# The temperature stage of a transformer kernel: transposed maxima and a constant block in the shift, 512-column score matmuls, one reduction for two folds

## The diff under test

- The maxima of each unit are transposed by TensorE right after they are made (`turn`), into bank 6 or 7, and ScalarE copies 64 rows of the result to `topT`, where the next stage reads them too. The 16 transposes and four copies after the loop go.
- The shift is two matmuls of 32 rows by 512 columns: the transposed maxima against `minus_one`, a block with -1 at each head's place, instead of two matmuls of 128 rows by 512 columns.
- The scores of a unit are two matmuls of 32 rows by 512 columns instead of eight by 128.
- Three pairs of banks rotate instead of four, since two banks take the transposes. `tops` gets a tile of its own for each unit.
- GpSimd writes both folds of a unit into one tile (three rotate), and VectorE sums them with one instruction over 2 x 8 x 64 elements a row instead of two over 8 x 64.
- After the loop, two of the three products that make the features are issued before the wait for the variance, and `minus_one` is made ahead of the loop.

The hunk that only renames signals is left out.

```diff
@@ -1689,13 +1689,12 @@
     with ExitStack() as tmp:
         def sb(nm, shape, dt=FP):
             return tmp.enter_context(nc.sbuf_tensor("t_" + nm, shape, dt))
-        minus = sb("minus_ident", [P, P])
         e = [sb(f"e{u}", [P, UH, S]) for u in range(2)]
         e2 = [K.xn[:, u * UH:(u + 1) * UH, :] for u in range(2)]
 
-        zf = [sb(f"zf{u}", [P, UH, S // 2]) for u in range(2)]
-        zf2 = [K.xnT[:, m * CT:(m + 1) * CT].rearrange("p (h k) -> p h k", h=UH) for m in range(4)]
-        z, z2, var = sb("z", [P, NH]), sb("z2", [P, NH]), sb("var", [P, NH])
+        halves = [sb(f"halves{m}", [P, 2, UH, S // 2]) for m in range(3)]
+        zz, var = sb("zz", [P, 2, NH]), sb("var", [P, NH])
+        z, z2 = zz[:, 0, :], zz[:, 1, :]
         sel = sb("sel", [P, 3, 3])
         qk, spread = sb("qk", [P, B]), sb("spread_t", [P, B, H])
         feats, h1, h2 = sb("feats_t", [3, NH]), sb("h1_t", [64, NH]), sb("h2_t", [64, NH])
@@ -1703,25 +1702,32 @@
         of_head = sb("of_head", [P, B, 2, 4, 4])
         own_row = K.ident[:, :].rearrange("p (j r) -> p j r", r=ROWS)[:, :, 0:4]
 
-        def scores_of(m):
-            return K.ps[:, 2 * m:2 * m + 2, :].rearrange("p a (h k) -> p (a h) k", k=S)
-
-        def at(tile, n):
-            return tile[:, n * UH:(n + 1) * UH]
+        def pair(n):
+
+            return 2 * (n % 3)
+
+        def scores_of(n):
+            return K.ps[:, pair(n):pair(n) + 2, :].rearrange("p a (h k) -> p (a h) k", k=S)
 
         def tops(n):
 
-            return K.tops[:, n // 2, 2 * (n % 2):2 * (n % 2) + 2, 0:4]
+            return K.tops[:, n, 2 * (n % 2):2 * (n % 2) + 2, 0:4]
+
+        def topT(n):
+
+            rows = slice(64 * (n % 2), 64 * (n % 2) + 64)
+            return K.topT[rows, n // 2 * S:(n // 2 + 1) * S], K.bank[6 + n % 2][rows, 0:S]
+
+        def bank3(i):
+            return K.bank[i][0:3, 0:NH].rearrange("p (b j m) -> p b j m", j=4, m=4)
 
         def bank4(i):
             return K.bank[i][:, 0:NH].rearrange("p (b j m) -> p b j m", j=4, m=4)
 
-        def by_unit(eng, step, lag, arrived=None):
+        def by_unit(step, lag):
 
             for n in range(UNITS + lag):
-                if arrived and n % (2 * BC) == 0 and 0 < n < UNITS:
-                    arrived(n // (2 * BC))
-                step(n, n % 4)
+                step(n)
 
         def unit(n):
             return 0 <= n < UNITS
@@ -1729,39 +1735,60 @@
         with nc.Block() as block:
             @block.tensor
             def _(pe):
-                pe.wait_ge(s["minus"], 1)
-
-                def step(n, m):
+                pe.wait_ge(s["minus"], 2)
+
+                def scores(n):
+                    if n >= 3:
+                        pe.wait_ge(s["exped"], n - 2)
+                    cols = slice(n // 2 * S, (n // 2 + 1) * S)
+                    for a in range(2):
+                        j = 2 * (n % 2) + a
+                        rows = slice(ROWS * j, ROWS * (j + 1))
+                        last = nc.tensor.matmul(K.bank[pair(n) + a][:, :], K.qT[rows, cols], K.k4[rows, :, cols],
+                                                start=True, stop=True, skip_group_check=True, tile_position=(ROWS * j, 0))
+                    last.then_inc(s["scores"], 1)
+
+                def turn(n):
+
+                    pe.wait_ge(s["top"], n + 1)
+                    if n >= 2:
+                        pe.wait_ge(s["topT"], n - 1)
+                    nc.tensor.transpose(K.bank[6 + n % 2][:, 0:S], K.tops[:, n, :, :].rearrange("p j r -> p (j r)"),
+                                        K.ident[:, :]).then_inc(s["turned"], 1)
+
+                def shift(n):
+                    pe.wait_ge(s["topT"], n + 1)
+                    cols = slice(n // 2 * S, (n // 2 + 1) * S)
+                    for a in range(2):
+                        j = 2 * (n % 2) + a
+                        rows = slice(ROWS * j, ROWS * (j + 1))
+                        last = nc.tensor.matmul(K.bank[pair(n) + a][:, :], K.topT[rows, cols],
+                                                K.minus_one[rows, :].unsqueeze(2).to_broadcast([ROWS, 4, S]),
+                                                start=False, stop=True, skip_group_check=True, tile_position=(ROWS * j, 0))
+                    last.then_inc(s["shifted"], 1)
+
+                def step(n):
+                    if unit(n - 1):
+                        turn(n - 1)
                     if unit(n):
-                        u = m % 2
-                        if n >= 4:
-                            pe.wait_ge(s["exped"], n - 3)
-                        for j in range(4):
-                            for a in range(2):
-                                last = score(nc, K, K.bank[2 * m + a][:, j * S:(j + 1) * S], 4 * (2 * u + a) + j, n // 2, True)
-                        last.then_inc(s["scores"], 1)
+                        scores(n)
                     if unit(n - 1):
-
-                        m1 = (m - 1) % 4
-                        pe.wait_ge(s["top"], n)
-                        for a in range(2):
-                            top4 = tops(n - 1)[:, a, :].unsqueeze(2).to_broadcast([P, 4, S])
-                            last = nc.tensor.matmul(K.bank[2 * m1 + a][:, :], minus[:, :], top4, start=False, stop=True,
-                                                    skip_group_check=True)
-                        last.then_inc(s["shifted"], 1)
-                by_unit(pe, step, 1)
+                        shift(n - 1)
+                by_unit(step, 1)
 
                 pe.wait_ge(s["exped"], UNITS)
-                for b in range(B):
-                    last = nc.tensor.transpose(K.bank[b // BC][:, (b % BC) * S:(b % BC + 1) * S],
-                                               K.tops[:, b, :, :].rearrange("p j r -> p (j r)"), K.ident[:, :])
-                    if b % BC == BC - 1:
-                        last.then_inc(s["tops_turned"], 1)
                 pe.wait_ge(s["consts"], 4)
                 pe.wait_ge(s["prod"], 1)
+                feats_of = (spread[:, :, :].rearrange("p b h -> p (b h)"),
+                            K.tops[:, :, :, :].rearrange("p (b u) j r -> p b u j r", u=2), var[:, :])
+                nc.tensor.matmul(K.bank[4][0:3, 0:NH], sel[:, 0, :], feats_of[0], start=True, stop=False,
+                                 skip_group_check=True)
+                for u in range(2):
+                    nc.tensor.matmul(bank3(4)[:, :, 2 * u:2 * u + 2, :], sel[:, 1, :], feats_of[1][:, :, u, 2 * u:2 * u + 2, 0:4],
+                                     start=False, stop=False, skip_group_check=True)
                 pe.wait_ge(s["vec"], 4)
-                for i, f in enumerate((spread[:, :, :].rearrange("p b h -> p (b h)"), K.tops[:, :, :, 0:4], var[:, :])):
-                    last = nc.tensor.matmul(K.bank[4][0:3, 0:NH], sel[:, i, :], f, start=(i == 0), stop=(i == 2))
+                last = nc.tensor.matmul(K.bank[4][0:3, 0:NH], sel[:, 2, :], feats_of[2], start=False, stop=True,
+                                        skip_group_check=True)
                 last.then_inc(s["feats_mm"], 1)
                 pe.wait_ge(s["feats"], 1)
                 nc.tensor.matmul(K.bank[5][0:64, 0:NH], K.w1L1[:, :], feats[:, :], start=True, stop=True).then_inc(s["h1_mm"], 1)
@@ -1774,21 +1801,23 @@
 
             @block.scalar
             def _(act):
-                def step(n, m):
-                    u = m % 2
+                def step(n):
+                    if unit(n - 1):
+                        u = (n - 1) % 2
+                        act.wait_ge(s["shifted"], n)
+                        if n >= 3:
+                            act.wait_ge(s["folded"], n - 2)
+                        nc.scalar.activation(e[u][:, :, :], scores_of(n - 1), ACT.Exp, scale=HD ** -0.5).then_inc(s["exped"], 1)
                     if unit(n):
-                        act.wait_ge(s["shifted"], n + 1)
-                        if n >= 2:
-                            act.wait_ge(s["folded"], n - 1)
-                        nc.scalar.activation(e[u][:, :, :], scores_of(m), ACT.Exp, scale=HD ** -0.5).then_inc(s["exped"], 1)
-                        if n >= 2:
-                            act.wait_ge(s["folded2"], n - 1)
-                        act.wait_ge(s["exped"], n + 1)
+                        act.wait_ge(s["turned"], n + 1)
+                        dst, src = topT(n)
+                        nc.scalar.activation(dst, src, ACT.Copy).then_inc(s["topT"], 1)
+                    if unit(n - 1):
+                        if n >= 3:
+                            act.wait_ge(s["folded2"], n - 2)
+                        act.wait_ge(s["exped"], n)
                         nc.scalar.activation(e2[u], e[u][:, :, :], ACT.Square).then_inc(s["squared"], 1)
-                by_unit(act, step, 0)
-                for c in range(NC):
-                    act.wait_ge(s["tops_turned"], c + 1)
```

(60 more changed lines are left out.)

## The program it belongs to

```python
qk = jnp.einsum('bhqd,bhkd->bhqk', Q, K)
scores = qk / math.sqrt(dk)
mean_sim = scores.mean(axis=(-2, -1))
max_sim = scores.max(axis=-1).mean(axis=-1)
probs = jax.nn.softmax(scores, axis=-1)
entropy_proxy = jnp.var(probs, axis=-1, ddof=1).mean(axis=-1)
feats = jnp.stack([mean_sim, max_sim, entropy_proxy], axis=-1)
hidden = jax.nn.gelu(_linear(feats, w1, b1), approximate=False)
hidden = jax.nn.gelu(_linear(hidden, w2, b2), approximate=False)
log_t = jnp.clip(_linear(hidden, w3, b3), LOG_T_MIN, LOG_T_MAX)
t = jnp.exp(log_t)[..., None]
attn_scores = qk / (2.0 * t)
attn = jax.nn.softmax(attn_scores, axis=-1)
out = jnp.einsum('bhqk,bhkd->bhqd', attn, V)
```

## Where the time went without the edit

| | us |
|---|---|
| time, median of 3 runs | 989.37 |
| lowest and highest run | 988.93, 991.16 |
| the profiled execution's own time | 989.93 |
| its span from the first to the last instruction | 988.1 |
| maximum of the first unit starts | 740.1 |
| maximum of the last unit starts | 836.3 |
| reciprocal of the sums starts (`L1852`) | 846.03 |
| first instruction of the next stage's GpSimd (`L1629`) | 861.82 |

### Profiler output for the unedited kernel

The page is one execution under the profiler, slowest core; times in us unless marked ns, Lnnn a source line. Parts: engine busy times, 40 slices in busy tenths (PEclk is TensorE's granted clock), DMA queues, the critical chain, the costliest instruction groups (busy, mean ns, idle before and its releaser), DMA issues. The chain is left out here.

```text
span 988.1 us, 12354 instructions
## 1 busy us (share of the span) xinstructions
PE 580.5 (59%) x3982; PEld 363.5 (37%) x4000; DVE 661.6 (67%) x2101; ACT 427.2 (43%) x830; POOL 133.8 (14%) x213
## 2 busy tenths in 40 slices
PE   3786100000003686555774489999699999499554
PEld 2354100000002534444561257777555555155412
DVE  5785999999997622321137658777566888445587
ACT  4351334444442131112115256666475666367444
POOL 7600000000000000000000000000005888200200
PEclk9898555555555785555565689999998999699856
DMA  2005500000002200000000000000100000000001
GB/s 66 0 1 166 168 16 0 1 1 0 1 1 72 58 0 0 0 1 0 1 0 1 0 1 2 2 2 2 43 1 1 2 1 1 0 2 2 1 0 43
DMA packets 19539, 16.28 MB, mean 16 GB/s; under 512 B 4434, under 2 KB 16658, under 8 KB 18962
## 3 DMA queue, kind: packets, MB, share of 16 engines
q1 hardware_dynamic: 19474, 15.49, 5.3%
HBM read 10.24 MB, written 5.24 MB: 16 GB/s over the span
## 5 line engine op out<-in xcount | busy, mean ns | idle before, releaser
L610 ACT ACTIVATE r_decayed<-r_hist,gb 128x64 f32<-128x64 f32 x256 | 75.4, 340 | 117.6 <-DVE r_hist L736 117.0
L792 PE MATMUL ps<-ident,xn 128*128 128x128 f32 x16 | 3.6, 422 | 200.4 <-PEq L568 200.4
L911 PE MATMUL ps<-x_gs,WT 128*128 128x16 f32 x254 | 76.4, 381 | 52.2 <-DVE x_gs L996 52.2
L996 DVE TENSOR_TENSOR x_gs<-x_state,x_gate 128x16 f32<-128x16 f32 x127 | 23.5, 185 | 118.4 <-ACT x_state L951 118.4
L911 PEld LDWEIGHTS ps<-x_gs,WT 128*128 128x128 f32 x254 | 63.5, 309 | 73.6 <-DVE x_gs L996 71.9
L951 ACT ACTIVATE x_state<-ps 128x16 f32<-128x16 f32 x128 | 23.5, 183 | 127.4 <-PE ps L911 119.8
L792 PEld LDWEIGHTS ps<-ident,xn 128*128 128x128 f32 x16 | 3.3, 226 | 200.5 <-issue 200.5
L1318 PEld LDWEIGHTS ps<-k,qT 32*128 32x128 f32 x1024 | 62.5, 188 | 39.3 <-issue 37.9
L1318 PE MATMUL ps<-k,qT 32*128 32x128 f32 x1024 | 74.6, 285 | 1.2 <-DVE t_minus_ident L1826 1.2
L1749 PE MATMUL ps<-tops,t_minus_ident 128*128 128x512 f32 x128 | 66.9, 648 | 0.8 <-DVE tops L1831 0.8
L1487 DVE TENSOR_REDUCE btop_t<-ps 128x8 f32<-128x1024 f32 x32 | 39.2, 1224 | 25.8 <-PE ps L1318 25.8
(11 more groups left out here) (389 smaller groups left out, 1363.4 us busy)
## 6 DMA issues: line engine op xcount, KB each, us to landing
qkv_dram<-f_qkv SPq DMA_DIRECT2D x3, 1024.0 KB, 6.4
heads_k<-qkv_dram SPq DMA_DIRECT2D x1, 1024.0 KB, 7.7
heads_v<-qkv_dram SPq DMA_DIRECT2D x1, 1024.0 KB, 8.7
heads_q<-qkv_dram SPq DMA_DIRECT2D x1, 1024.0 KB, 5.3
o_dram<-heads_q SPq DMA_DIRECT2D x1, 1024.0 KB, 4.5
out_dram<-x_res SPq DMA_DIRECT2D x4, 256.0 KB, 2.3
x_raw<-in_L_ffn_w_dram SPq DMA_DIRECT2D x2, 256.0 KB, 2.7
ctrl_W<-in_L_attn_ctrl_W_dram SPq DMA_DIRECT2D x1, 272.0 KB, 3.3
```

Of the source, the lines that this page charges most:

```text
L610: nc.scalar.activation(decayed[:, h, :, :], hist[:, t, h, :, 0:HD], ACT.Copy, scale=gam[:, h, t:t + 1]).then_inc(s["decayed"], 1)
L911: nc.tensor.matmul(K.bank[t // TC][:, (t % TC) * B:(t % TC + 1) * B], K.wt["L0_xattn_A"], gs[:, t % 2, :], start=False, stop=True, skip_gr ...
```

## A guess before measuring

The prediction took TensorE to bound the loop; 31 steps from 3.01 to 2.57 us save 13.6 us, and with start, last shift and after-loop terms 15.5 us, 989.4 to 973.9 us. It predicted 974 us, 967 to 983 us.

## Timing with the edit

The edit cost 2.1% of the run time.

The changed kernel is slower: 1010.35 us as the median of 4 runs (1009.81 to 1010.64) against 989.48 us for the kernel before (4 runs), a ratio of 1.0207 with a 95% interval of 1.0191 to 1.0223.

A forecast was written before the change was run, and what follows sets the result against it.

The forecast's parts named there:

- TensorE sets the pace before, 3.01 us a unit: Old temperature-stage loop: TensorE never idle, 1.1 us of scores and 1.9 us of shift per unit.
- Scores and shift of two row blocks need 0.9 to 1.0 us each: New loop: inferred from the next stage's eight four-block instructions in 1.14 us; with the transpose, about 2.1 us of TensorE.
- A chain of scores, maximum and transpose, and three other engines, meet at about 2.5 us; 2.57 us a unit: New loop: scores 0.95, maximum 1.23, transpose and signals 0.3 us; close limits disturb each other; 31 steps give 13.6 us.
- The sum of both folds costs VectorE as much as a maximum; the copy 0.3 us: New loop, estimates: VectorE's fold sum as long as its 1.23 us maximum, about 2.5 us together; ScalarE's copy 0.3 us.
- The start at the lower clock takes 1 us of the gain: Start of the temperature stage: TensorE's work still counts double at the lower clock, so 1 us is given back.
- After the loop about 2 us are saved: After the loop: two 1.06 us feature products and constant-block preparations, about 2.4 us together, leave; last sum 0.5 us longer.
- the 1 us forecast for the sooner end of the last shift: End of the loop: the last unit's shift ends about 1 us sooner.
- The strongest way to the other side: Loop: TensorE idle a fifth of each unit keeps half clock, 3.6 us a unit, about 1,006 us; slower's chance 0.06.

## Afterwards

### Why the prediction was wrong

**The cause.** The changed kernel is slower because its loop runs at the lower level of TensorE's clock (0.50 of full speed): from 742 us to the end of the loop, where the kernel before had 1.00 from 752 us on. A unit of the loop takes 3.81 us instead of 3.01 us, and 31 steps from the first maximum to the last take 118.1 us instead of 96.2 us. That is 21.9 us more, where the whole execution got 20.8 us longer. That the clock is the cause is shown by a kernel with all of the change and one useless matmul of 128 rows by 384 columns more in each unit: its clock rose to 1.00, a unit took 2.71 us, the 31 steps 88.7 us, and the kernel 979.64 us instead of 1010.35 us. So the low clock cost about 30.7 us; with the clock up by that matmul, the changed kernel is 1.0% faster than the kernel before (a ratio of 0.990).

**What keeps the clock low** is the shift by matmuls of 32 rows (one row block) in place of 128. With that one part undone the clock was 1.00 again and the kernel took 990.22 us; with the eight short score matmuls put back instead the clock stayed at 0.50 and the kernel took 1011.11 us. Filling TensorE's idle time is not enough to bring the clock up: when the additional matmul had 32 rows instead of 128, TensorE was busy for 10.00 us of 10, the clock was 0.50, and the kernel took 1020.08 us. Nor is the low clock in the first unit the whole reason: with the wide additional matmul in the first 10 units only, the clock was up at 1.00, fell to 0.50 within three units of the last one, and stayed there, and the kernel took 1000.12 us. The times 1011.11, 1020.08 and 1000.12 us are of one run each.

The Trainium skill ("TensorE: Matmul & The Clock Gate", "What's actually happening") says that the clock has two levels, 1.2 and 2.4 GHz, that activity releases the throttle, and that the level is set by how busy the engine has been. The two levels agree with these traces (0.50 and 1.00). The busy time of the profile doesn't follow that rule here: 10.00 us of 10, nearly all of it in matmuls of 32 rows, left the clock at 0.50, and the measurement decides.

**Point by point.**

- *TensorE sets the pace before, 3.01 us a unit.* Right: it was busy for 48.00 of 48 us, at 1.00.
- *Scores and shift of two row blocks need 0.9 to 1.0 us each.* This is the step that failed. It took the full clock for granted: the sum has no term for a loop at the lower level. At 0.50 the scores take 2.07 us, beside the shift. That alone is 0.95 us of the 1.10 us between a unit of 3.81 us and one of 2.71 us; the rest is the slower transpose (0.41 us instead of 0.25 us from its start to that of the scores). At full clock the size would have been near, 1.12 us, though two blocks were not quicker than four: the next stage's eight instructions on four blocks take 1.14 us. Scores and shift don't add up, as the forecast had it, since they overlap: transpose, scores and shift together took 1.82 us at full clock, not 2.1 us.
- *A chain of scores, maximum and transpose, and three other engines, meet at about 2.5 us; 2.57 us a unit.* The mechanism was right and the size a little low. At full clock the unit is 2.71 us, with the additional matmul and without it: 1.23 us of maximum, about 0.3 us of transpose and signals, and 1.12 us of scores in place of 0.95 us, which share TensorE with the shift. (Without the additional matmul this was seen in one unit, just before the clock fell.) Over 31 steps that is 4.3 us less gain.
- *The sum of both folds costs VectorE as much as a maximum; the copy 0.3 us.* Right: 1.21 us and 0.27 us.
- *The start at the lower clock takes 1 us of the gain.* For this kernel the term missed altogether, as the lower clock lasts through the loop. With the wide additional matmul, 31 steps took 88.7 us, 4.7 us above 31 times 2.71; before it was 2.9 us above 31 times 3.01. So with the clock up the start takes 1.8 us of the gain.
- *After the loop about 2 us are saved.* Right: reciprocal to next stage took 14.0 us instead of 15.8 us, and last maximum to reciprocal 9.5 us instead of 9.7 us (8.5 us with the clock up, which is the 1 us forecast for the sooner end of the last shift).
- *The strongest way to the other side: the clock stays at half, 3.6 us a unit, 1,006 us.* That came about, at 3.81 us and 1010.35 us. It had been given only a chance of 0.06. The reason named for it, TensorE idle for a fifth of each unit, isn't borne out either: TensorE was idle for 0.90 us of 3.81 us, about a quarter, but with that time filled by matmuls of 32 rows the clock stayed down. The runs put it on the rows.

So the forecast had the full-clock time of the new kernel nearly right (979.64 us was measured with the clock held up, 974 us forecast) and the wrong level of the clock.

### What to carry to other kernels

Before a full-array matmul is cut down to one row block, ask what else in the loop keeps the clock up: here the "wasteful" shift of 128 rows, 1.9 us of each 3.01 us, was what did it. Forecast such a change at both levels of the clock, and give the lower one a real chance when little 128-row work is left. If a loop sits at 0.50, one matmul of 128 rows in its idle time is a quick test: if the granted clock rises and the kernel gets faster with more work, the clock was the cause.

### What the runs showed of the hardware

- A busy TensorE and a low clock go together: 10.00 us of 10 busy and 0.50 with 32-row matmuls of 512 and 384 columns beside one 128-row transpose of 128 columns a unit. As many columns over 128 rows in the additional matmul gave 1.00, and the loop's 31 steps took 88.7 us instead of 127.5 us (one profile each, on two chips whose times for the kernel before differ by 0.4%).
- Matmuls of different row blocks overlap, even across two products: four score instructions of one unit and four shift instructions of the other, each 1.06 to 1.22 us long at 0.50, took 2.5 us together (780.55 to 783.05 us). At full clock eight such instructions took 1.57 us, where four of 128 rows and as many columns took 1.99 us. The Trainium skill ("TensorE: Matmul & The Clock Gate", "Part 3: Packing small matmuls — row/col tiling") says that tiles in different row groups overlap; the trace agrees.
- Five hundred and twelve columns in one score matmul or four times 128 made no difference worth having at full clock: 1.13 us against 1.16 us.
- What stays open: the next stage holds 1.00 (882 to 910 us in the kernel before) with 32-row matmuls on four blocks side by side, together with matmuls of 128 rows. Which of the two holds it there wasn't tried. Nor was it tried whether 32-row matmuls without a gap would hold a clock that is already up.
